# Moving two down products behind the last heads' turn and giving the last feed-forward half pass eight PSUM banks

## The chip, the cores and the metric

The kernel runs on one core of one Trainium2 chip. The metric is the device time of one execution in microseconds; before the change the median of three runs is 909.75 us (908.82 to 911.7).

## The reference

One layer of a hybrid model over `x` of 2 batches x 512 tokens x 256 channels in float32, four residual blocks in a row:

```python
x = x + attn_a(layernorm(x))   # state-space block
x = x + ffn(layernorm(x))      # feed-forward, first time
x = x + attn_b(layernorm(x))   # 16 heads, top 64 keys of each query, softmax
x = x + ffn(layernorm(x))      # the same feed-forward, second time
```

The feed-forward is a dense layer with a routed low-rank part. For each token the router takes the two largest of 8 experts; both experts share `W1` and `W2` and have rank-16 additions of their own:

```python
probs = softmax(x @ Wr + br); w, idx = top_k(probs, 2)
base_h1 = x @ W1 + b1                                  # 256 -> 1024
t1 = einsum('td,erd->ter', x, A1)                      # ranks in, 8 experts x 16
l1 = einsum('ter,efr->tef', t1, B1) * SCALING
ca = gelu(base_h1[:, None, :] + l1) * combine[:, :, None]
mix = ca.sum(axis=1)
t2 = einsum('tef,erf->ter', ca, A2)                    # ranks out
out = mix @ W2 + combine.sum(-1, keepdims=True) * b2 + einsum('ter,edr->td', t2, B2) * SCALING
```

## The kernel before

The core runs a state-space part, the first feed-forward, the attention and the second feed-forward. The attention goes in 32 groups of four heads and 128 queries; a Python loop over steps `k` writes out, for every engine, what stands in its queue in each step, and cross-engine order is kept by semaphores. Into these steps the feed-forward is woven. It runs in passes `r`: r=0 and r=1 are the two batches of the first feed-forward, and r=2 to r=5 are the four *half passes* of the second one, 256 tokens (two tiles of 128) each. A half pass can start only when the attention has finished its tiles. `EPILOGUE[r]` is the step in which half pass r starts, and the functions `tensor_first`, `tensor_second`, `scalar_first` and so on say which piece stands in step offset `o` (0 to 10) on which engine, ahead of or behind the attention's own pieces. Half passes start eight steps apart, so that r=5 starts at offset 8 of r=4. All groups of the attention are done by then: from there only r=4's end and r=5 are left. `halves(k)` puts the later half pass first within a step.

The pieces of a half pass, with the lines that the profile shows:

- *head turn* and *output product* (`turn_heads`, L1618; `finish`, L1627): the attention's output is transposed on TensorE, copied by ScalarE (L1866) and multiplied by `wo`; VectorE adds the residual (L2213) and takes the moments (L957 to L963), GpSimd the power -1/2 (L933), VectorE the normed rows (L970).
- *turn, router and ranks in* (`pe_turn` L764, `pe_logits` L780 and L784): the normed rows are transposed, ScalarE copies (L886), TensorE computes the logits (L780) and `t1` (L784), ScalarE copies `t1` (L892).
- *routing* (`dve_route`, L981 to L990): VectorE adds the bias and finds the two experts; TensorE spreads their indices (*index*, L797), ScalarE copies and takes the exponential (L910, L899), TensorE spreads the second expert's weight (*weights*, L810), ScalarE copies it (L917), VectorE masks `t1` with the index (L1004, L1015).
- *hidden*: for each of eight blocks `f` of 128 hidden channels a *base* (`pe_base`, L837, two matmuls), then two *slots*, one for each expert (`pe_slot`, L846), which add the low-rank part to the base in its PSUM bank. ScalarE takes the gelu after each slot (L927): the second slot needs the first one's gelus. GpSimd multiplies the second expert's activations by the weight, two blocks at a time (`pool_scale_pair`, L946).
- *ranks* (`pe_ranks`, L857): eight matmuls for each expert. VectorE masks and adds them to `t2` (L1004, L1049) and adds the experts' activations up to `mix` (`dve_mix_pair`, L1035).
- *down* (`pe_down`, L875 and L877): for each of the two token tiles, eight matmuls of `mix` and one of `t2`; VectorE writes the result into `x` (`dve_out`, L1060), and a DMA stores each tile.

PSUM has eight banks of 512 float32 values a partition. During the attention banks 0 to 5 belong to it. `RUNS` gives each pass its banks; r=2 to r=5 all use `PART`, that is banks 6 and 7 alone. A bank of `hidden` holds two blocks, so four blocks are in flight and block `f` waits for the second gelus of block `f-4`. Both token tiles of a down lie in the two halves of bank 7, and VectorE takes them out only when both are finished. Each queue runs in order; the half passes in `QUICK` (r=4 and r=5) have their pieces closer together.

A float32 matmul instruction shows as two records in the trace, so one down of nine matmuls has 18 records.

Of the kernel before, what the change touches and what calls it, by code (L numbers as in the profile page):

```python
# [643 lines left out]
class Ffn:  # L644
# [142 lines left out]
    def ranks_in(self, r):  # L787
        own = self.bank(r, "logits")
        return self.T.ps[:, own[1], :] if r < BATCH else self.T.ps[:, own[0], HALF:SEQ]

# [23 lines left out]
    def hidden_bank(self, r, f):  # L814
        own = self.bank(r, "hidden")
        if r >= BATCH:
            return self.T.ps[:, own[f // 2 % 2], (f % 2) * HALF:(f % 2 + 1) * HALF]
        return self.T.ps[:, own[f % len(own)], :]

    def pe_base(self, pe, r, f):  # L820
        T, xT, n = self.T, self.xT(r), len(self.bank(r, "hidden"))
        if r >= BATCH:
            if f % 2 == 0:
                if f >= 4:
                    pe.wait_ge(self.s_g[1], r * FT + f - 2)
                elif f == 0:
                    pe.wait_ge(self.s_wT, r + 1)
                else:
                    pe.wait_ge(self.s_x, self.tiles_until(r))
        elif f >= n:  # L830
            pe.wait_ge(self.s_g[1], r * FT + f - n + 1)
        elif f == 0 and self.bank(r, "hidden") == self.bank(r, "weights"):
            pe.wait_ge(self.s_wT, r + 1)
        elif r and self.shares(r, "hidden"):
            pe.wait_ge(self.s_x, r * TPB)
        for k in range(KD):
            pe.matmul(self.hidden_bank(r, f), T.w1[:, k, f * P:(f + 1) * P], xT[:, k, :], stop=False,  # L837
                      start=(k == 0 and (r < BATCH or f % 2 == 0)), skip_group_check=True)
# [10 lines left out]
    def pe_ranks(self, pe, r, s, part=range(FT)):  # L849
        T, out = self.T, self.T.ps[:, self.bank(r, "ranks")[s], self.cols(r)]  # L850
        pe.wait_ge(self.s_g[1], (r + 1) * FT if r < BATCH or s else r * FT + 6)
        for f in part:
            if s:
                pe.wait_ge(self.s_sc, self.sums_until(r) + (f + 1 if r < BATCH else f // 2 + 1))
            else:
                pe.wait_ge(self.s_g[0], r * FT + f + 1)
            last = pe.matmul(out, T.w2a[:, f, DM:DM + P], self.act(r, s, f), start=(f == 0), stop=(f == FT - 1))  # L857
        if f == FT - 1:
            last.then_inc(self.s_rk[s], 1)

    def down_out(self, r, t):
        own = self.bank(r, "down")
        return self.T.ps[:, own[t % 2], 0:DM] if r < BATCH else self.T.ps[:, own[0], t * DM:(t + 1) * DM]

    def pe_down(self, pe, r, t):
        T, cols = self.T, slice(t * P, (t + 1) * P)
        out = self.down_out(r, t)
        if t >= 2:
            pe.wait_ge(self.s_x, r * TPB + t - 1)
        else:  # L870
            pe.wait_ge(self.s_mix, self.sums_until(r + 1))
            if r >= BATCH or self.bank(r, "down") == self.bank(r, "ranks"):
# [100 lines left out]
    def dve_route(self, dve, r):  # L973
        T, n = self.T, self.tiles(r)
        dve.wait_ge(self.s_lg, r + 1)
        if r:
            dve.wait_ge(self.s_ixp, r)
            dve.wait_ge(self.s_wTp, r)
        if r >= BATCH:
            dve.wait_ge(self.s_t1, r + 1)  # L980
# [74 lines left out]
    def dve_out(self, dve, r, t):  # L1055
        until = self.tiles_until(r)
        dve.wait_ge(self.s_dn, until + (t + 1 if r < BATCH else 2))
        if r >= BATCH:
# [12 lines left out]
PART = dict(turn=(6,), logits=(6,), index=(6,), weights=(6,), hidden=(6, 7), ranks=(6, 7), down=(7,))  # L1071
RUNS = [WIDE, PAIR, PART, PART, PART, PART]
FRONT = 4
# [4 lines left out]
LAST = 10  # L1078
QUICK = (4, 5)
STEPS = range(-1, max(EPILOGUE.values()) + LAST + 1)  # L1080
# [110 lines left out]
def tensor_first(F, pe, r, o):  # L1191

    if r in QUICK and o >= 4:
        if o < 6:
# [17 lines left out]
    elif o in (5, 7):  # L1212
        for f in range(2 * o - 10, 2 * o - 6):
            F.pe_slot(pe, r, f, 1)
    elif o == 8:
        F.pe_ranks(pe, r, 1)
    elif o == 10:
        F.pe_down(pe, r, 1)


def tensor_second(F, pe, r, o):

    if r in QUICK and o >= 4:
        if o < 6:
            for f in range(4 * (o - 4), 4 * (o - 4) + 4):
                F.pe_slot(pe, r, f, 1)
        elif o == 6:
            F.pe_ranks(pe, r, 1)
        elif o == 7:
            F.pe_down(pe, r, 0)  # L1230
            F.pe_down(pe, r, 1)
    elif o == 2:
# [15 lines left out]
def scalar_first(F, act, r, o):  # L1248

    if r in QUICK and o >= 4:  # L1250
        if o < 6:
# [68 lines left out]
def attention(nc, T, F, out):  # L1320
# [8 lines left out]
    with ExitStack() as ctx:  # L1329
# [658 lines left out]
        def _(pool):  # L1988
# [135 lines left out]
            for k in STEPS:  # L2124
# [436 lines left out]
```

## Time and profile before

| | |
|---|---|
| Median of three runs | 909.75 us (908.82 to 911.7) |
| The profiled execution | 917.99 us |
| Its span, first to last instruction | 916.2 us |
| TensorE busy (PE) | 752.8 us, 82% of the span |
| VectorE busy (DVE) | 554.5 us, 61% |
| ScalarE busy (ACT) | 445.0 us, 49% |
| GpSimd busy (POOL) | 317.1 us, 35% |
| Mean granted TensorE clock | 0.845 of full speed |
| Chain that ended last | PE 46%, DVE 15%, ACT 9%, issue 6% of the span |

Engine busy shares are means over the whole span; the change concerns its last 62 us. A timeline row gives the start in us from the span's start, the length of the merged group in us, engine, line and operation, what is written from what, the shapes, the count of records, and in brackets the engine's idle time just before and what ended it. Matmuls are pipelined: the last record of a group is drawn some 0.15 us longer than the distance to the next group, so distances between starts are the better measure of a group's cost. In window rows PEclk is the granted clock, 1.00 for 2.4 GHz and 0.50 for 1.2 GHz.

### The profile page before, as it was taken

What the parts mean: (1) busy time and instruction counts of PE and PEld (TensorE: products, weight loads), DVE (VectorE), ACT (ScalarE), POOL (GpSimd) and SP (SyncE); (2) the same over time, 40 slices, a digit from 0 to 9 for tenths busy, and PEclk for the clock granted to TensorE, in tenths of its full rate; (3) what the DMA queues carried; (4) which work ended last, traced back from release to release, by engine and by line L of the source; (5) the groups of instructions that cost most, each with busy time, mean ns of one, the idle gap of its engine ahead of it and who ended that gap; (6) DMA issues with size and microseconds to landing.
All of it is one profiled execution on the core that took longest, in us unless ns stands there. A gap on an engine that the chain in (4) does not pass through costs nothing.

```text
span 916.2 us, 13703 instructions
## 1 busy us (share of the span) xinstructions
PE 752.8 (82%) x4052; PEld 492.7 (54%) x4052; DVE 554.5 (61%) x1711; ACT 445.0 (49%) x1307; POOL 317.1 (35%) x906
## 2 busy tenths in 40 slices
PE   0867786858996899879699789988899888989788
PEld 0425533535464543456455465656566565667566
DVE  1555544554144215998877878886989977881312
ACT  0332233211401338846557566888656986545031
POOL 2131302321401035743544536455333645433011
PEclk9977888987997989989768875977887788779979
DMA  9000000000000000000000000000000000000000
GB/s 331 21 1 1 1 1 1 0 1 0 0 1 1 3 1 1 2 1 3 1 2 2 4 2 3 2 2 2 1 14 3 1 3 1 14 2 1 13 1 11
DMA packets 7112, 10.34 MB, mean 11 GB/s; under 512 B 1216, under 2 KB 5952, under 8 KB 7008
## 3 DMA queue, kind: packets, MB, share of 16 engines
q1 hardware_dynamic: 7008, 9.23, 2.9%
q8 instruction: 32, 0.52, 0.2%
q14 instruction: 72, 0.59, 0.2%
HBM read 8.13 MB, written 1.05 MB: 10 GB/s over the span
## 4 chain that ended last, share of the span: by engine, by line
PE 46%; DVE 15%; ACT 9%; issue 6%; DVEq 0%; POOL 0%; ACTq 0%
PE ps L875 6%; PE ps L837 6%; PE ps L857 4%; PE ps L1743 4%; ACT a_junk L1916 4%; PE ps L846 4%; PE ps L1687 3%; PE ps L1554 3%; PE ps L1763 2%; DVE a_below L2303 2%; DVE a_below L2296 2%; DVE a_y L2258 2%; DVE a_m L2301 2%; PE ps L1748 2%; PE ps L784 1%
## 5 line engine op out<-in xcount | busy, mean ns | idle before, releaser
L1916 ACT ACTIVATE a_junk<-a_y,a_thr 128x260 bf16<-128x260 f32 (+3 forms) x256 | 141.6, 566 | 0.0
L1939 ACT ACTIVATE a_prT<-ps 128x256 f32<-128x256 f32 (+3 forms) x128 | 48.7, 432 | 56.3 <-PE ps L1748 56.3
L837 PE MATMUL ps<-xnT,w 128*128 128x256 f32 (+1 forms) x192 | 67.3, 496 | 2.2 <-ACT wk L927 1.3
L846 PE MATMUL ps<-f_tm,b1l 128*128 128x256 f32 (+1 forms) x192 | 65.4, 470 | 4.1 <-ACT wq L927 2.0
L2296 DVE SCALAR_TENSOR_TENSOR a_below<-a_y,a_thr 128x260 f32<-128x260 f32 (+3 forms) x128 | 65.2, 551 | 0.5 <-DVE xn L2364 0.5
L2258 DVE TENSOR_SCALAR_CACHE_REDUCE a_y<-ps,a_little 128x260 f32<-128x260 f32 (+3 forms) x64 | 33.4, 552 | 45.7 <-PE ps L1690 38.7
L2303 DVE MATCH_REPLACE8 a_below<-a_m,a_below 128x260 f32<-128x260 f32 (+3 forms) x128 | 60.7, 485 | 0.0
L2093 POOL TENSOR_TENSOR a_place<-a_rank,a_c 128x60 f32<-128x60 f32 x32 | 11.8, 368 | 138.1 <-ACT a_junk L1916 128.0
L2351 DVE TENSOR_SCALAR a_mb<-a_y,a_thr,a_lift 128x260 bf16<-128x260 f32 (+3 forms) x128 | 51.2, 465 | 12.6 <-ACT a_flags L1924 11.6
L2305 DVE MAX8 a_m<-a_below 128x8 f32<-128x260 f32 (+3 forms) x128 | 57.0, 490 | 0.0
L2301 DVE MAX8 a_m<-a_below 128x8 f32<-128x260 f32 (+3 forms) x128 | 57.0, 488 | 0.0
L837 PEld LDWEIGHTS ps<-xnT,w 128*128 128x128 f32 x192 | 39.8, 213 | 23.7 <-issue 14.9
L1916 ACT ACTIVATION_READ_ACCUMULATOR a_junk<-a_y,a_thr 128x1 f32 x256 | 51.8, 202 | 0.0
L846 PEld LDWEIGHTS ps<-f_tm,b1l 128*128 128x128 f32 x192 | 36.2, 197 | 21.1 <-issue 11.0
L2258 DVE TENSOR_SCALAR_CACHE_REDUCE a_y<-ps,f_aT 128x260 f32<-128x260 f32 (+3 forms) x64 | 33.5, 551 | 17.6 <-PE ps L1690 12.5
L1932 ACT ACTIVATE a_tailT<-ps 16x128 f32<-16x128 f32 x32 | 8.5, 265 | 68.7 <-PE ps L1730 68.7
L1687 PE MATMUL ps<-f_aT 32*128 32x260 f32 (+3 forms) x128 | 31.0, 566 | 11.0 <-DVE a_y L2258 11.0
L240 PE MATMUL ps<-ident,xn 128*128 128x128 f32 x32 | 7.0, 389 | 37.0 <-DVE xn L227 36.3
L875 PE MATMUL ps<-w2a,f_aT 128*128 128x256 f32 x128 | 32.0, 407 | 5.5 <-DVE f_tm L1049 3.9
L1743 PE MATMUL ps<-f_aT 32*128 32x128 f32 x320 | 32.7, 342 | 4.3 <-ACT a_prT L1939 4.3
L1916 ACT ACTIVATE a_junk<-a_y,f_aT 128x260 bf16<-128x260 f32 (+3 forms) x64 | 35.5, 570 | 0.0
L1916 ACT ACTIVATE a_junk<-a_y,a_little 128x260 bf16<-128x260 f32 (+3 forms) x64 | 35.4, 563 | 0.0
(353 smaller groups left out, 1806.7 us busy)
## 6 DMA issues: line engine op xcount, KB each, us to landing
w2a<-in_w2a SPq DMA_DIRECT2D x1, 1536.0 KB, 13.4
w_in<-in_w_in SPq DMA_DIRECT2D x1, 1288.0 KB, 9.1
x<-in_x SPq DMA_DIRECT2D x1, 1024.0 KB, 5.2
w<-in_w SPq DMA_DIRECT2D x1, 1024.0 KB, 11.9
out<-x SPq DMA_DIRECT2D x8, 128.0 KB, 1.8
w_out<-in_w_out SPq DMA_DIRECT2D x1, 512.0 KB, 10.1
b1l<-in_b1l SPq DMA_DIRECT2D x1, 512.0 KB, 12.5
wq<-in_wq SPq DMA_DIRECT2D x1, 512.0 KB, 8.9
```

Of the source, the lines that this page charges most:

```text
L837: pe.matmul(self.hidden_bank(r, f), T.w1[:, k, f * P:(f + 1) * P], xT[:, k, :], stop=False, start=(k == 0 and (r < BATCH or f % 2 == 0)), ...
L846: pe.matmul(self.hidden_bank(r, f), T.b1l[:, f * P:(f + 1) * P], self.tm[:, s, self.cols(r)], start=False, stop=True, skip_group_check=Tru ...
L875: pe.matmul(out, self.act(r, 0, f)[:, cols], T.w2a[:, f, 0:DM], start=(f == 0), stop=False)
L1687: pe.matmul(banks(g, u), qT[own, mq, t * P:(t + 1) * P], kT[own, half, 0:top], start=True, stop=False, skip_group_check=True)
L1743: pe.matmul(ps[:, TB[u % 2], j * P:(j + 1) * P], ops[b].kT[own, half, j * P:(j + 1) * P], ops[b].qT[own, mq, t * P:(t + 1) * P], start=(j ...
L1916: act.activation(junk[:, u % 2, 0:width(g)], y[:, g % YR, u, 0:width(g)], ACT.Sign, bias=bias(u), scale=-1.0, accum_out=out[:, g % 2, u:u ...
L2258: dve.tensor_scalar(y[:, g % YR, u, 0:scored(g)], banks(g, u), ops[b].shift[:, t, h:h + 1], None, ALU.add, ALU.max, accum_out=ymax[:, g % ...
L2296: dve.scalar_tensor_tensor(z, yu, thr2[:, q, u:u + 1], yu, ALU.is_lt, ALU.mult).then_inc(s_low, 1)
L2301: dve.max(m16[:, q, u, 0:8], z).then_inc(s_low, 1)
L2303: dve.match_replace(z, m16[:, q, u, 0:8], z, SENT).then_inc(s_low, 1)
L2305: dve.max(m16[:, q, u, 8:16], z).then_inc(s_m16, 1)
L2351: dve.tensor_scalar(mb[:, q, u, 0:wd], y[:, g % YR, u, 0:wd], thr[:, q, 0, u:u + 1], lift[:, q, u:u + 1], ALU.is_lt, ALU.add).then_inc(s_m ...
```

## The change

Four things are done, all at the end of the program.

1. r=4's two downs (offset 7 before) stand at offsets 9 and 10: the first follows r=5's output product, the second stands behind r=5's first four bases. r=4's outputs on VectorE move from offset 8 to offset 10, which is ahead of r=5's routing.
2. r=5 has banks of its own, `ALONE`: hidden in 4, 5, 2, 3 (all eight blocks at once), logits and ranks in 0 and 1, the downs in 6 and 7, one tile each.
3. r=5's bases no longer wait for the weights: four stand behind the router, two behind the index, two behind the weights. All 8 first slots come then, all 8 second ones, ranks, downs.
4. Waits fall away: r=5's routing no longer waits for ScalarE's copy of `t1`, ranks not for the last gelus, each down matmul waits for its own pair of `mix` alone, and an output for its own tile.

The core of the diff:

```diff
-RUNS = [WIDE, PAIR, PART, PART, PART, PART]
+ALONE = dict(turn=(6,), logits=(0, 1), index=(6,), weights=(6,), hidden=(4, 5, 2, 3), ranks=(0, 1), down=(6, 7))
+RUNS = [WIDE, PAIR, PART, PART, PART, ALONE]
...
-QUICK = (4, 5)
+QUICK, FINAL = 4, 5
...
     def pe_ranks(self, pe, r, s, part=range(FT)):
-        pe.wait_ge(self.s_g[1], (r + 1) * FT if r < BATCH or s else r * FT + 6)
+        if r != FINAL:
+            pe.wait_ge(self.s_g[1], (r + 1) * FT if r < BATCH or s else r * FT + 6)
...
         if t >= 2:
             pe.wait_ge(self.s_x, r * TPB + t - 1)
-        else:
+        elif r != FINAL:
             pe.wait_ge(self.s_mix, self.sums_until(r + 1))
...
         for f in range(FT):
+            if r == FINAL:
+                pe.wait_ge(self.s_mix, self.sums_until(r) + f // 2 + 1)
             pe.matmul(out, self.act(r, 0, f)[:, cols], T.w2a[:, f, 0:DM], start=(f == 0), stop=False)
...
 def tensor_first(F, pe, r, o):
-    if r in QUICK and o >= 4:
+    if r == FINAL:
+        if o == 2:
+            F.pe_turn(pe, r)
+            F.pe_logits(pe, r)
+            for f in range(4):
+                F.pe_base(pe, r, f)
+        elif o == 3:
+            F.pe_index(pe, r)
+            F.pe_base(pe, r, 4)
+            F.pe_base(pe, r, 5)
+            F.pe_weights(pe, r)
+            F.pe_base(pe, r, 6)
+            F.pe_base(pe, r, 7)
+        elif o == 4:
+            for s in range(2):
+                for f in range(FT):
+                    F.pe_slot(pe, r, f, s)
+        elif o == 5:
+            F.pe_ranks(pe, r, 0)
+            F.pe_ranks(pe, r, 1)
+        elif o == 6:
+            F.pe_down(pe, r, 0)
+            F.pe_down(pe, r, 1)
+    elif r == QUICK and o >= 4 and o < 8:
...
 def tensor_second(F, pe, r, o):
-        elif o == 7:
-            F.pe_down(pe, r, 0)
-            F.pe_down(pe, r, 1)
...
 def vector_first(F, dve, r, o):
+    if r == FINAL and o >= 4:
+        if o == 5:
+            F.dve_ranks_first(dve, r)
+            for j in range(4):
+                F.dve_mix_pair(dve, r, j)
+            F.dve_ranks_second(dve, r)
+        elif o == 6:
+            F.dve_out(dve, r, 0)
+            F.dve_out(dve, r, 1)
...
 def vector_second(F, dve, r, o):
-        elif o == 8:
+        elif o == 10:
             F.dve_out(dve, r, 0)
             F.dve_out(dve, r, 1)
```

TensorE's queue after the attention's last transpose (L1707), before. L875 and L877 are r=4's downs, L1618 the head turn, L1627 the output product:

```order
L1707 MATMUL ps<-ident,a_ohT 128x128 [waits a_ohT,a_ob]
L875 MATMUL ps<-w2a,wq 128x256 [waits f_t2,f_mix]
L875 MATMUL ps<-w2a,wq 128x256 x3
L875 MATMUL ps<-w2a,xnT 128x256 x4
L877 MATMUL ps<-b2l,f_tm 128x256 [waits f_t2]
L875 MATMUL ps<-w2a,wq 128x256 [waits f_t2,f_mix]
L875 MATMUL ps<-w2a,wq 128x256 x3
L875 MATMUL ps<-w2a,xnT 128x256 x4
L877 MATMUL ps<-b2l,f_tm 128x256 [waits f_t2]
L1618 MATMUL ps<-ident,xn 128x128 [waits f_t20,a_prod,a_on]
L1618 MATMUL ps<-ident,xn 128x128 x3
L1627 MATMUL ps<-wo,xn 128x256 [waits a_oT]
```

The same place now (L1751 the last transpose, L1662 the head turn, L1671 the output product, L878 and L880 a down, L764 r=5's turn):

```order
L1751 MATMUL ps<-ident,a_ohT 128x128 [waits a_ohT,a_ob]
L1662 MATMUL ps<-ident,xn 128x128 [waits f_t20,a_prod,a_on]
L1662 MATMUL ps<-ident,xn 128x128 x3
L1671 MATMUL ps<-wo,xn 128x256 [waits a_oT]
L1671 MATMUL ps<-wo,xn 128x256 x3
L878 MATMUL ps<-w2a,wq 128x256 [waits f_t2,f_mix]
L878 MATMUL ps<-w2a,wq 128x256 x3
L878 MATMUL ps<-w2a,xnT 128x256 x4
L880 MATMUL ps<-b2l,f_tm 128x256 [waits f_t2]
L764 MATMUL ps<-ident,xn 128x128 [waits f_xn]
```

The turn and the product have passed both downs, and one down stands between the product and r=5's turn. Next TensorE's queue at r=5's router, index and weights, before:

```order
L780 MATMUL ps<-w_ra,xnT 128x8 x3
L784 MATMUL ps<-xnT,w_ra 128x256 x2
L797 MATMUL ps<-ident_b,f_idb 128x128 [waits f_t1,f_idb]
L797 MATMUL ps<-ident_b,f_idb 128x128 x3
L810 MATMUL ps<-ident,f_ex 128x128 [waits f_ix,f_ex]
L810 MATMUL ps<-ident,f_ex 128x128
L837 MATMUL ps<-xnT,w 128x256 [waits f_wT]
L837 MATMUL ps<-xnT,w 128x256 x3
L846 MATMUL ps<-f_tm,b1l 128x256 [waits f_tm] x2
```

and now:

```order
L780 MATMUL ps<-w_ra,xnT 128x8 x3
L784 MATMUL ps<-xnT,w_ra 128x256 x2
L837 MATMUL ps<-xnT,w 128x256 x8
L878 MATMUL ps<-w2a,wq 128x256 [waits f_t2,f_mix]
L878 MATMUL ps<-w2a,wq 128x256 x3
L878 MATMUL ps<-w2a,xnT 128x256 x4
L880 MATMUL ps<-b2l,f_tm 128x256 [waits f_t2]
L797 MATMUL ps<-ident_b,f_idb 128x128 [waits f_t1,f_idb]
L797 MATMUL ps<-ident_b,f_idb 128x128 x3
L837 MATMUL ps<-xnT,w 128x256 x4
L810 MATMUL ps<-ident,f_ex 128x128 [waits f_ix,f_ex]
L810 MATMUL ps<-ident,f_ex 128x128
```

Eight matmuls of bases and the second down are between ranks-in (L784) and index (L797), four of bases between index and weights (L810), and no base waits. VectorE's queue from the last normalise (L2364) to the routing, before (L1060 are r=4's outputs, L2213 the residual, L970 the normed rows, L981 the start of the routing):

```order
L2364 TENSOR_TENSOR xn<-ps,a_rinv 128x4x16 [waits a_dve]
L1060 SCALAR_TENSOR_TENSOR x<-ps,f_w,x 128x256 [waits a_on,a_dve,f_xa,f_dn]
L1060 SCALAR_TENSOR_TENSOR x<-ps,f_w,x 128x256 [waits f_xa,f_dn]
L2213 TENSOR_TENSOR x<-ps,x 128x2x256 [waits a_f,a_oa]
...
L970 TENSOR_SCALAR xn<-x,ln_mv,ln_r 128x256 [waits f_rstd]
L970 TENSOR_SCALAR xn<-x,ln_mv,ln_r 128x256
L981 TENSOR_TENSOR f_lg<-ps,rows 128x16 [waits f_wTp,f_t1,f_ixp,f_lg]
```

and now:

```order
L2408 TENSOR_TENSOR xn<-ps,a_rinv 128x4x16 [waits a_dve]
L2257 TENSOR_TENSOR x<-ps,x 128x2x256 [waits a_on,a_dve,a_f,a_oa]
...
L973 TENSOR_SCALAR xn<-x,ln_mv,ln_r 128x256 [waits f_rstd]
L973 TENSOR_SCALAR xn<-x,ln_mv,ln_r 128x256
L1063 SCALAR_TENSOR_TENSOR x<-ps,f_w,x 128x256 [waits f_xa,f_dn] x2
L984 TENSOR_TENSOR f_lg<-ps,rows 128x16 [waits f_wTp,f_ixp,f_lg]
```

r=4's two outputs have gone behind the residual and the normed rows and stand directly ahead of the routing.

## Rows read from the trace of the kernel before

**Rows 1.** Chain that ended last, from 820 us: shares of its lines.
```profile
by line: PE ps L875 14.7%; PE ps L837 13.1%; PE ps L857 11.7%; PE ps L846 9.1%; issue 7.8%; PE ps L1743 4.7%; ACT L927 2.6%; ACT a_prT L1939 2.2%; ACT wq L927 2.2%; PE ps L1627 2.1%; PE ps L784 2.0%; PE ps L780 1.9%; PE ps L877 1.8%; ACT xn
```

**Rows 2.** Timeline of TensorE, 854 to 880 us (start, length, engine, line, operation).
```profile
854.26 0.27 PE L1707 MATMUL ps<-ident,a_ohT 128*128 128x128 f32 x1
855.61 1.96 PE L875 MATMUL ps<-w2a,wq 128*128 128x256 f32 x8 [1.07 <-DVE f_tm L1049]
...
859.57 1.89 PE L875 MATMUL ps<-w2a,wq 128*128 128x256 f32 x8
...
863.45 0.60 PE L1618 MATMUL ps<-ident,xn 128*128 128x128 f32 x4
864.74 1.99 PE L1627 MATMUL ps<-wo,xn 128*128 128x256 f32 x8 [0.69 <-ACT xn L1866]
870.11 0.86 PE L764 MATMUL ps<-ident,xn 128*128 128x128 f32 x4 [3.38 <-DVE xn L970]
871.66 1.88 PE L780 MATMUL ps<-w_ra,xnT 128*128 128x8 f32 x8 [0.69 <-ACT xnT L886]
873.40 2.05 PE L784 MATMUL ps<-xnT,w_ra 128*128 128x256 f32 x4
877.12 0.61 PE L797 MATMUL ps<-ident_b,f_idb 128*128 128x128 bf16 x4 [1.67 <-DVE f_idb L989]
878.52 1.22 PE L810 MATMUL ps<-ident,f_ex 128*128 128x128 f32 x4 [0.79 <-ACT f_ex L899]
```

**Rows 3.** The same timeline, 880 to 907 us.
```profile
880.22 3.78 PE L837 MATMUL ps<-xnT,w 128*128 128x256 f32 x8 [0.47 <-ACT f_wT L917]
...
884.91 1.89 PE L837 MATMUL ps<-xnT,w 128*128 128x256 f32 x8
886.63 3.09 PE L846 MATMUL ps<-f_tm,b1l 128*128 128x256 f32 x12
...
905.05 1.97 PE L875 MATMUL ps<-w2a,wq 128*128 128x256 f32 x8 [1.18 <-DVE f_tm L1049]
```

**Rows 4.** Timeline of VectorE, 855 to 914 us.
```profile
855.59 0.22 DVE L2364 TENSOR_TENSOR xn<-ps,a_rinv 128x64 f32<-128x64 f32 x1
...
866.84 0.69 DVE L2213 TENSOR_TENSOR x<-ps,x 128x512 f32<-128x512 f32 x1 [2.31 <-PE ps L1627]
...
876.00 0.17 DVE L981 TENSOR_TENSOR f_lg<-ps,rows 128x16 f32<-128x16 f32 x1 [5.62 <-ACT f_t L892]
...
879.93 0.42 DVE L1015 TENSOR_TENSOR f_tm<-f_tm 128x256 f32<-128x256 f32 x1
...
903.97 0.48 DVE L1004 SCALAR_TENSOR_TENSOR f_tm<-f_idxT,cols,ps 128x256 f32<-128x256 bf16 x1 [0.62 <-issue]
...
913.10 0.88 DVE L1060 SCALAR_TENSOR_TENSOR x<-ps,f_w,x 128x256 f32<-128x256 f32 x2 [8.19 <-PE ps L877]
```

**Rows 5.** Windows: stretch, length, busy of PE, PEld, DVE, ACT, POOL, PEclk.
```profile
867.00:870.00 3.00, 0.00 (x0) 0.00 (x0) 2.06 (x8) 0.00 (x0) 0.73 (x1) 1.00 0.00 0
872.00:874.00 2.00, 2.00 (x10) 1.91 (x10) 0.00 (x0) 0.00 (x0) 0.00 (x0) 0.50 0.00 0
884.00:886.00 2.00, 2.00 (x10) 1.70 (x10) 0.00 (x0) 0.84 (x2) 0.00 (x0) 0.93 0.00 0
797.50:799.00 1.50, 1.50 (x12) 1.38 (x11) 1.50 (x5) 1.32 (x8) 0.04 (x1) 0.99 0.52 174
799.00:801.00 2.00, 1.14 (x3) 0.34 (x1) 1.19 (x7) 0.83 (x4) 1.75 (x5) 0.50 0.00 1
```

**Rows 6.** Timeline of TensorE at r=4's router, 797 to 800 us.
```profile
797.60 1.06 PE L780 MATMUL ps<-w_ra,xnT 128*128 128x8 f32 x8
798.51 1.63 PE L784 MATMUL ps<-xnT,w_ra 128*128 128x256 f32 x4
```

**Rows 7.** Timeline of ScalarE, 880 to 886 us.
```profile
880.18 1.28 ACT L927 ACT_TABLE_LOAD   x1
885.11 0.84 ACT L927 ACTIVATE wq<-ps,cols 128x256 f32<-128x256 f32 x2 [3.64 <-PE ps L846]
```

**Rows 8.** Timeline of GpSimd, 889 to 891 us.
```profile
889.54 1.27 POOL L946 TENSOR_TENSOR wk<-wk,f_wT 128x512 f32<-128x512 f32 x1 [19.93 <-ACT wk L927]
```

More of the change, by code:

```diff
@@ L788, in ranks_in @@
         own = self.bank(r, "logits")
-        return self.T.ps[:, own[1], :] if r < BATCH else self.T.ps[:, own[0], HALF:SEQ]
+        return self.T.ps[:, own[1], self.cols(r)] if len(own) > 1 else self.T.ps[:, own[0], HALF:SEQ]
     def pe_index(self, pe, r):
@@ L816, in hidden_bank @@
         if r >= BATCH:
-            return self.T.ps[:, own[f // 2 % 2], (f % 2) * HALF:(f % 2 + 1) * HALF]
+            return self.T.ps[:, own[f // 2 % len(own)], (f % 2) * HALF:(f % 2 + 1) * HALF]
         return self.T.ps[:, own[f % len(own)], :]
@@ L822, in pe_base @@
         if r >= BATCH:
-            if f % 2 == 0:
+            if f % 2 == 0 and n == 2:
                 if f >= 4:
@@ L862, in down_out @@
         own = self.bank(r, "down")
-        return self.T.ps[:, own[t % 2], 0:DM] if r < BATCH else self.T.ps[:, own[0], t * DM:(t + 1) * DM]
+        return self.T.ps[:, own[t % 2], 0:DM] if len(own) > 1 else self.T.ps[:, own[0], t * DM:(t + 1) * DM]
     def pe_down(self, pe, r, t):
@@ L978, in dve_route @@
             dve.wait_ge(self.s_wTp, r)
-        if r >= BATCH:
+        if r >= BATCH and r != FINAL:
             dve.wait_ge(self.s_t1, r + 1)
@@ L1056, in dve_out @@
         until = self.tiles_until(r)
-        dve.wait_ge(self.s_dn, until + (t + 1 if r < BATCH else 2))
+        dve.wait_ge(self.s_dn, until + (t + 1 if len(self.bank(r, "down")) > 1 else 2))
         if r >= BATCH:
@@ L1214, in tensor_first @@
             F.pe_slot(pe, r, f, 1)
-    elif o == 8:
+    elif o == 8 and r < QUICK:
         F.pe_ranks(pe, r, 1)
@@ L1221, in tensor_second @@
 def tensor_second(F, pe, r, o):
-    if r in QUICK and o >= 4:
+    if r == FINAL:
+        return
+    if r == QUICK and 4 <= o < 8:
         if o < 6:
@@ L1248, in scalar_first @@
 def scalar_first(F, act, r, o):
-    if r in QUICK and o >= 4:
+    if r == FINAL and o >= 4:
+        if o == 4:
+            for s in range(2):
+                for f in range(FT):
+                    F.act_gelu(act, r, f, s)
+    elif r == QUICK and o >= 4:
         if o < 6:
@@ L1264, in scalar_second @@
 def scalar_second(F, act, r, o):
-    if r in QUICK and o >= 4:
+    if r == FINAL and o >= 4:
+        return
+    if r == QUICK and o >= 4:
         if o < 6:
@@ L1279, in vector_first @@
 def vector_first(F, dve, r, o):
-    if r in QUICK and o >= 4:
+    if r == FINAL and o >= 4:
+        if o == 5:
[6 more added lines that the diff above has]
+            F.dve_out(dve, r, 1)
+    elif r == QUICK and o >= 4:
         if o == 7:
@@ L1296, in vector_second @@
 def vector_second(F, dve, r, o):
-    if r in QUICK and o > 4:
+    if r == FINAL and o > 4:
+        return
+    if r == QUICK and o > 4:
         if o == 6:
@@ L1301, in vector_second @@
             F.dve_mix_pair(dve, r, 1)
-        elif o == 8:
+        elif o == 10:
             F.dve_out(dve, r, 0)
@@ L2148, in _ @@
                         F.pool_rstd(pool, r)
-                    elif r in QUICK and 5 <= o <= 6:
+                    elif r >= QUICK and 5 <= o <= 6:
                         F.pool_scale_pair(pool, r, 2 * (o - 5))
                         F.pool_scale_pair(pool, r, 2 * (o - 5) + 1)
-                    elif r not in QUICK and o in (5, 7):
+                    elif r < QUICK and o in (5, 7):
                         F.pool_scale_pair(pool, r, o - 5)
```

## The prediction

> **What bounds the kernel now.** I read the page first: TensorE (PE in the rows) is busy 82% of the span and holds most of the chain that ended last. Then I read that chain in order of time, because the diff touches only the third and the fourth half pass of the feed-forward (r=4 and r=5), which lie at the end. From 854 us on nothing else is left to run; the chain goes through TensorE and, between its pieces, through short trips to ScalarE, VectorE and GpSimd [rows 1]. So each idle gap of TensorE after 854.5 is a loss on the path, and its records are worth their length. The timeline of TensorE shows both [rows 2, 3]: gaps of 1.07 (downs waiting for the ranks' sum), 0.69, 3.38 (the normalisation), 0.69, 1.67 (routing on VectorE), 0.79 and 0.47. In the hidden stage, x12 rows of 3.09 stand where eight records take 1.72 and twelve would take 2.75, twice 0.35 of waiting for gelus; then 1.18 ahead of the last downs. Together 10.6 us. The windows show the second loss: the granted clock is 1.00 while the engine idles at 867, 0.50 (the 1.2 GHz level of the two) in the routing, and back at 1.00 (2.4 GHz) near 884 [rows 5]. At the low level eight records of the bases took 3.78 instead of 1.89 [rows 3]. Against rows at the high level it cost 1.85 in router and ranks-in (871.66 to 875.45, against 0.91 for the router at the high level and 1.03 for four full records, half of 1.72 and the drain), 0.6 in the weights (1.22 against the head turn's 0.60), 0.26 in the transposes (0.86 against 0.60) and 1.9 in the bases: 4.6 us [rows 2, 3, 6].
>
> The profiled execution took 917.99 us, its span 916.2, so 1.8 lie around it; the median of the runs shown is 909.75, 8.2 lower. I work out the profiled tail and take the same difference off the median.
>
> **The change, part by part.** I follow the path from the last normalise, which ends at 855.81 [rows 4].
>
> *Head turn first.* Its transposes waited behind both downs until 863.45. Now they wait only for the normalise: start 855.9, 7.55 earlier. Transposes to VectorE's residual is 3.39 (863.45 to 866.84), so the residual starts at 859.3, and the normed rows let TensorE go 3.27 later (866.84 to 870.11), at 862.55. The price is a wait of 1.4 instead of 1.07 ahead of the turn.
>
> *First down of r=4 into the normalisation's gap.* Its 18 records take 3.9 (859.57 to 863.45). The output product issues until 857.2 + 1.73 = 858.9, so the down holds the engine until 862.8: the 3.38 gap is full and the turn of r=5 is 0.25 late. Nothing else waits for it.
>
> *Routing with bases and the second down.* Transposes to router took 1.55 here, partly at the low clock; the head turn's 1.29 at the high one is nearer: router at 864.1. Another half pass had the router's eight small records at 1.00: 0.91 from first to next [rows 6]. Four ranks-in records take 0.87, half of the 1.72 of eight. Then 16 records of bases (3.45) and the second down (3.9): until 873.4 with the drain. On VectorE the two outputs of r=4 now stand ahead of the routing, wait for this down, and the routing is queued behind them: 0.04 + 0.88 for the outputs, then 1.12 from routing to index (876.00 to 877.12). The index starts at 875.5 instead of 877.1. So of the downs' 7.8 us and the gaps, only 1.6 has been gained so far; TensorE has 3.45 of bases behind it, though, and stands idle 2.1 in the place of 1.67.
>
> *Rest of the half pass.* From the index: 0.45, bases 1.73, weights 0.43 (four such records warm, as the transposes), bases 1.73: 4.3. Gelu inputs wait for the masked ranks, which came 3.2 behind the index (877.12 to 880.35), so they are hidden. The table load of 1.28 follows the weights' copy [rows 7] and ends near 880.1, behind bases until 879.8 and ahead of the first gelu: hidden, else up to 1.3. Then 32 slot records at 0.216, 6.9; with all hidden banks apart no base waits for a gelu. Gelus take 0.42 each [rows 7], as long as a slot's two records, so ScalarE keeps pace and the second slots do not wait. Ranks 6.9: the second set needs GpSimd's four products at 1.27 [rows 8]. The first pair of second gelus ends near 885.3, so they run from 885.4 to 890.5; TensorE asks for the first at 890.2 and for the last at 892.8. Hidden; without that cover up to 1.3. The downs (7.8) start right behind: the 1.18 wait for the ranks' sum shrinks to nothing, as the sum is now asked for by the ninth matmul alone, and VectorE has it 1.0 after the last ranks (903.97 to 904.90 before), while eight matmuls take 3.45. 875.5 + 4.3 + 6.9 + 6.9 + 7.8 + 0.15 = 901.6. With a bank of its own for each tile the first output runs beside the second down, so one of 0.48 remains: 902.1, against 913.98. At the high clock throughout the tail is 11.9 us shorter.
>
> *Clock.* The tail has no 3.38 gap any more, but three waits of 1.4, 0.7 and 2.1. Rows speak against taking these as harmless: near 799 the clock fell in a stretch in which TensorE was never idle (1.50 of 1.50), in the middle of router and ranks-in [rows 5, 6]. On the other side the engine waited 1.07 near 855 and 3.38 near 867 before any fall of this tail [rows 2]. So the bounds are 0 and, with no reason that excludes more, the doubling of everything in rival C; the nearest figure is what this tail lost before, 4.6. A spell that covers eight full records costs 1.9 [rows 3]. I take one to two spells, 2.7 us, since the wait for the index is longer than any but the 3.38 one. That leaves 9.2.
>
> The Trainium skill (TensorE: Matmul & The Clock Gate, HAM oscillation) has it that pauses of TensorE above a certain length bring the half clock, and advises against them. By it all three waits here would be too short and the sum 11.9; the rows near 799 disagree, since no pause came before that fall.
>
> Forecast: 918.0 - 9.2 = 908.8 profiled, 900.5 for the median.
>
> **Rivals.**
> A. *The clock stays up.* For it: the downs fill the long gap. Against: the fall near 799 [rows 5]. Time 909.75 - 11.9 = 897.9.
> B. *The clock is low for as long as before.* A fall in the wait ahead of the head turn makes product and first down slow, or one at the router lasts through the bases. Cost 4.6 to 6: 909.75 - 11.9 + 4.6 to 6 = 902.5 to 903.9. Against: long filled stretches follow, and in one such stretch (880 to 884) it rose before.
> C. *Slower than before.* The clock falls in the 1.4 us wait and does not rise until the weights. From the product on 1.73 + 3.9 + 0.43 + 0.9 + 0.87 + 3.45 + 3.9 + 0.45 + 1.73 = 17.4 us of high-clock work then take twice as long: 17.4 - 11.9 = 5.5 slower, 915. It decides at 11.9 us of such work. Against: 5.6 us of unbroken full records stand at its start.
> D. *The wide stage does not close.* Slots wait for gelus, ranks for GpSimd, downs for sums; the gaps of before (0.7 + 1.18) come back, with table load and products uncovered (1.3 + 1.3), beside my 2.7 of clock: 4.5 worse, 905. Against: the counts above, each of which has some slack.
>
> **How the numbers follow.** Forecast (one to two spells with 0.5 to either side, 7.8 to 10.5 faster, 899.3 to 902.0) 0.58; A 0.19; B 0.13; D 0.05; C 0.03; 0.02 for anything else. The range leaves out C and D, and with a median that moves by about a microsecond (908.82 to 911.7) goes from 897.3 to 904. About 0.3%, 2.7 us, is what a measurement of this kernel can tell from no change: faster 0.94, same 0.03, slower 0.03.
>
> **What would show it.** Right: no gap above 0.5 between the output product and r=5's turn; the residual some 7.5 us earlier than before, counted from the normalise; one gap of about 2.1 ahead of the index, ended by VectorE; then no idle of TensorE over 0.3 until the last down. Windows of that tail at 1.00 but for one or two stretches. Wrong: clock 0.50 across bases and second down (B, C); idle before ranks or downs released by GpSimd or VectorE (D); a start of the tail that differs from 854.5 would mean the attention moved, which the order excludes as a planned effect.

## The result and the profile after

Over 20 runs of each kernel the change takes the median from 913.83 to 906.57 us; the ratio is 0.9908, with a 95% interval of 0.9885 to 0.9931. That is faster by 6.3 to 10.5 us, 8.4 in the middle: clear of the noise, and well under 2%. The forecast had 9.2 of 909.75, a ratio of 0.990. The forecast time, 900.5, and its range, 897.3 to 904.0, are wrong: the kernel before itself came out 4 us above the three runs that were shown.

The profiled execution of the changed kernel took 902.43 us, its span 900.6. The first and the last of the following rows of VectorE bound the *tail*, which I count from the end of the last normalise to the end of the last output:

```profile
850.43 0.22 DVE L2408 TENSOR_TENSOR xn<-ps,a_rinv 128x64 f32<-128x64 f32 x1
...
868.46 0.87 DVE L1063 SCALAR_TENSOR_TENSOR x<-ps,f_w,x 128x256 f32<-128x256 f32 x2 [10.76 <-PE ps L880]
869.25 0.16 DVE L984 TENSOR_TENSOR f_lg<-ps,rows 128x16 f32<-128x16 f32 x1
...
898.00 0.48 DVE L1063 SCALAR_TENSOR_TENSOR x<-ps,f_w,x 128x256 f32<-128x256 f32 x1 [3.40 <-PE ps L880]
```

From 850.65 to 898.48 are 47.83 us, where it was 855.81 to 913.98, or 58.17 [rows 4]: 10.3 less. The other 5.2 us between the two spans lie ahead of the tail, in work that the change does not touch. The two middle rows show the order that the change made: the routing (L984) stands directly behind r=4's outputs, which waited for the second down.

TensorE in the same stretch, start and length in us, idle time in brackets:

```profile
850.72 0.66 PE L1662 MATMUL ps<-ident,xn 128*128 128x128 f32 x4 [1.33 <-DVE xn L2408]
852.06 1.99 PE L1671 MATMUL ps<-wo,xn 128*128 128x256 f32 x8 [0.69 <-ACT xn L1910]
853.89 1.89 PE L878 MATMUL ps<-w2a,wq 128*128 128x256 f32 x8
...
857.77 0.60 PE L764 MATMUL ps<-ident,xn 128*128 128x128 f32 x4
859.06 1.06 PE L780 MATMUL ps<-w_ra,xnT 128*128 128x8 f32 x8 [0.69 <-ACT xnT L889]
...
870.36 0.40 PE L797 MATMUL ps<-ident_b,f_idb 128*128 128x128 bf16 x4 [1.93 <-DVE f_idb L992]
870.59 2.68 PE L837 MATMUL ps<-xnT,w 128*128 128x256 f32 x8
873.07 1.06 PE L810 MATMUL ps<-ident,f_ex 128*128 128x128 f32 x4
873.92 2.46 PE L837 MATMUL ps<-xnT,w 128*128 128x256 f32 x8
876.22 7.07 PE L846 MATMUL ps<-f_tm,b1l 128*128 128x256 f32 x32
...
890.03 1.89 PE L878 MATMUL ps<-w2a,wq 128*128 128x256 f32 x8
```

The 3.38 gap of [rows 2] is gone: the first down (853.89) ends where the turn (L764) starts. Of the seven gaps before the hidden stage four are left. Behind the index (870.36) there is no bracket at all: 32 slot records stand as one group of 7.07, where [rows 3] shows groups that wait for gelus, and the downs start at 890.03 without the 1.18 wait. The groups of 2.68, 1.06 and 2.46 behind the index are longer than their kind (1.95, 0.61 and 1.89 where the clock stayed up, in the run with the routing first below); the windows say why:

```profile
868.00:871.00 3.00, 1.07 (x8) 0.64 (x8) 1.81 (x11) 0.21 (x1) 0.00 (x0) 1.00 0.26 87
871.00:872.00 1.00, 1.00 (x6) 0.83 (x5) 0.41 (x3) 0.49 (x2) 0.00 (x0) 0.83 0.00 0
872.00:874.00 2.00, 2.00 (x8) 1.72 (x8) 1.97 (x6) 0.00 (x0) 0.00 (x0) 0.50 0.04 8
874.00:875.50 1.50, 1.50 (x6) 1.26 (x6) 0.17 (x1) 1.32 (x2) 0.00 (x0) 0.64 0.00 0
876.00:883.00 7.00, 7.00 (x34) 6.17 (x33) 0.00 (x0) 5.58 (x14) 1.28 (x2) 1.00 0.00 0
```

The third number from the right is the granted clock. It falls near 871.7, 1.3 us behind the end of the wait for the index, and is back near 875.1: one short stretch at the low level, a *spell* as the prediction calls it, in place of the long one from 870.6 to 884.3 before [rows 5]. Its cost can be read between two starts: from the index to the first slot are 876.22 - 870.36 = 5.86 us here and 4.18 where the clock stayed up (873.82 to 878.00 with the routing first), so 1.7.

### The profile page after: what moved, and what is told of

It reads as the page before. It is cut to its first block, busy times and chain, and to the rows that moved or that the text cites. A ratio compares the mean times of both kernels' runs of the same rounds, so it can differ in the third digit from the quotient of the medians.

```text
span 900.6 us, 13698 instructions
## 1 busy us (share of the span) xinstructions
PE 745.1 (83%) x4052; PEld 489.2 (54%) x4052; DVE 556.2 (62%) x1711; ACT 444.8 (49%) x1307; POOL 319.4 (35%) x906
## 4 chain that ended last, share of the span: by engine, by line
PE 48%; DVE 15%; ACT 8%; issue 5%; DVEq 1%; POOL 0%; ACTq 0%
PE ps L837 6%; PE ps L878 6%; PE ps L846 5%; PE ps L858 4%; PE ps L1787 4%; PE ps L1731 4%; ACT a_junk L1960 3%; PE ps L1598 3%; PE ps L1807 2%; DVE a_below L2340 2%; DVE a_below L2347 2%; DVE a_m L2345 2%; DVE a_y L2302 2%; PE ps L1792 2%; DVE a_mb L2395 1%
## 5 line engine op out<-in xcount | busy, mean ns | idle before, releaser
L837 PE MATMUL ps<-xnT,w 128*128 128x256 f32 (+1 forms) x192 | 71.2, 521 | 1.0 <-ACT wk L930 0.5
L837 PEld LDWEIGHTS ps<-xnT,w 128*128 128x128 f32 x192 | 42.9, 230 | 23.3 <-issue 14.9
L878 PE MATMUL ps<-w2a,f_aT 128*128 128x256 f32 x128 | 33.6, 422 | 5.5 <-DVE f_tm L1052 3.9
L233 POOL TENSOR_TENSOR ln_r<-ln_ve,half 128x4 f32<-128x4 f32 x4 | 4.3, 1080 | 87.8 <-DVE ln_ve L221 87.8
```

## The experiments

Each run's tail is measured as above. The intervals of the ratios overlap from one edit to the next, so the edits are told apart by their tails, one or two profiles each. The filler and the late bases ran once each and have no ratio.

**The changed kernel again**, no edit.

> The changed kernel once more, as the measure for the other runs on this chip. Both theories agree on it: ratio to the kernel before near 0.991, tail (from the end of the last normalise on VectorE to the end of the last output) near 47.8 us against 58.2 before. On the missed absolute time: if the level of both kernels moves from one execution to the next, and the three runs shown for the kernel before merely lay low, then the kernel before has a median of 912 to 916 here and the changed one of 904 to 908. If the change itself was worth less than worked out while the level stands still, the kernel before is near 909.8 and the changed one near 906.

Ratio 0.9874 (0.9836 to 0.9912), medians 903.63 against 915.87; tail 47.83 again. The kernel before lies 6 us above the 909.75 of the first three runs, as the first of the two expectations has it; the changed one stays 12 below it, a little under the 904 to 908 that were named.

**Only the downs moved**, in the kernel before:

```diff
 def tensor_second(F, pe, r, o):
-        elif o == 7:
+        elif o == 7 and r == 5:
             F.pe_down(pe, r, 0)
             F.pe_down(pe, r, 1)
+        elif o == 9 and r == 4:
+            F.pe_down(pe, r, 0)
+        elif o == 10 and r == 4:
+            F.pe_down(pe, r, 1)
...
 def vector_second(F, dve, r, o):
-        elif o == 8:
+        elif o == (10 if r == 4 else 8):
```

> From the kernel before, only the move of the third half pass's downs and outputs; the last half pass keeps its two banks and its old order. Theory 1 (TensorE's queue bounds the tail; each part is worth the idle time it fills): index 16.3 us behind the normalise instead of 21.3, the rest as before (34.4 at the high clock, 36.9 as profiled), so a tail of 50.6 to 53.1, 5 to 7.6 shorter than before. Theory 2 (the move of the downs into the normalisation's gap is where the gain comes from, the banks are small change): a tail of 48 to 49. Theory 3 (what was won is the clock, not the idle time): tail 58.2 minus at most 4.6, if its windows stand at 1.00.

Ratio 0.9928 (0.9891 to 0.9965). The tail is 902.43 + 0.88 - 851.58 = 51.7, within theory 1's 50.6 to 53.1:

```profile
851.35 0.23 DVE L2368 TENSOR_TENSOR xn<-ps,a_rinv 128x64 f32<-128x64 f32 x1
...
902.43 0.88 DVE L1060 SCALAR_TENSOR_TENSOR x<-ps,f_w,x 128x256 f32<-128x256 f32 x2 [8.19 <-PE ps L877]
```

```profile
867.82 0.40 PE L797 MATMUL ps<-ident_b,f_idb 128*128 128x128 bf16 x4 [1.94 <-DVE f_idb L989]
869.01 1.09 PE L810 MATMUL ps<-ident,f_ex 128*128 128x128 f32 x4 [0.79 <-ACT f_ex L899]
870.57 2.97 PE L837 MATMUL ps<-xnT,w 128*128 128x256 f32 x8 [0.47 <-ACT f_wT L917]
```

The index comes 16.2 us behind the normalise; from there the old gaps stand as before (1.94, 0.79, 0.47, and 1.18 ahead of the last downs). Theory 2 falls. Theory 3 falls too: 6.4 us are gained, more than the 4.6 that the clock cost before, and the clock still fell once (low from 869.2 to 872.6).

**Only the banks and the bases**, the downs back in their old place:

```diff
 def tensor_first(F, pe, r, o):
-    elif o == 10:
+    elif o == 10 and r < QUICK:
         F.pe_down(pe, r, 1)
...
 def tensor_second(F, pe, r, o):
...
             F.pe_ranks(pe, r, 1)
+        elif o == 7:
+            F.pe_down(pe, r, 0)
+            F.pe_down(pe, r, 1)
...
-    elif o == 9:
+    elif o == 9 and r < QUICK:
         F.pe_down(pe, r, 0)
...
 def vector_second(F, dve, r, o):
-        elif o == 10:
+        elif o == 8:
             F.dve_out(dve, r, 0)
```

> From the changed kernel, only the third half pass's downs and outputs back in their old place, ahead of the head turn. Theory 1: the turn of the last half pass starts 14.3 us behind the normalise as before, bases cover the routing so that the index comes at 20.9 at the high clock, and 26.6 follow: a tail of 47.5 at the high clock and up to 50.5 with the clock's losses, so the banks and the bases alone give 8 to 10.6 of the 10.3 and the downs' move adds only 1 to 2 on top. Theory 2: only 2 to 4 us shorter than before, 54 to 56.

Ratio 0.9934 (0.9894 to 0.9973), tail 904.63 + 0.48 - 854.67 = 50.4, at the upper end of theory 1's 47.5 to 50.5, since the 3.38 gap and the fall of the clock at its end are back. The split came out less even than worked out: the banks alone give 7.7 where 8 to 10.6 were named, and the downs' move adds 2.6 on top, not 1 to 2.

```profile
854.44 0.23 DVE L2411 TENSOR_TENSOR xn<-ps,a_rinv 128x64 f32<-128x64 f32 x1
...
904.63 0.48 DVE L1063 SCALAR_TENSOR_TENSOR x<-ps,f_w,x 128x256 f32<-128x256 f32 x1 [3.40 <-PE ps L880]
```

```profile
868.97 0.76 PE L764 MATMUL ps<-ident,xn 128*128 128x128 f32 x4 [3.38 <-DVE xn L973]
870.42 1.88 PE L780 MATMUL ps<-w_ra,xnT 128*128 128x8 f32 x8 [0.69 <-ACT xnT L889]
872.15 2.05 PE L784 MATMUL ps<-xnT,w_ra 128*128 128x256 f32 x4
873.99 4.84 PE L837 MATMUL ps<-xnT,w 128*128 128x256 f32 x16
878.67 0.39 PE L797 MATMUL ps<-ident_b,f_idb 128*128 128x128 bf16 x4
```

```profile
866.00:869.50 3.50, 0.53 (x4) 0.40 (x4) 2.29 (x8) 0.00 (x0) 0.73 (x1) 1.00 0.00 0
869.60:876.00 6.40, 5.71 (x19) 4.87 (x18) 1.03 (x9) 0.98 (x2) 0.00 (x0) 0.50 0.00 0
```

Here the wait for the routing is wholly hidden behind bases (no bracket at L797), as VectorE's outputs are out of its way. So the parts overlap: 6.4 alone and 7.7 alone make 10.3 together, not 14.2. The rows place the missing 3.8, by an estimate:

- Some 1.7 is idle time. The banks alone fill the wait of 1.67 ahead of the index; on top of the moved downs they do not, because there the outputs hold up the routing and the wait stands at 1.93.
- Some 2.0 is the clock. It cost 4.9 before, 1.5 with the downs alone, 3.1 with the banks alone and 1.7 with both, taking each group at the low level against its kind at the high one: 3.4 and 1.8 gained alone, 3.2 together.

**The routing ahead of the outputs** on VectorE:

```diff
 def vector_second(F, dve, r, o):
-        elif o == 10:
-            F.dve_out(dve, r, 0)
-            F.dve_out(dve, r, 1)
...
     elif o == 3:
+        if r == FINAL:
+            F.dve_out(dve, QUICK, 0)
+            F.dve_out(dve, QUICK, 1)
         F.dve_weights(dve, r)
```

> From the changed kernel, VectorE's two outputs of the third half pass behind the routing of the last one instead of ahead of it. Theory 1: the idle time of 1.93 us of TensorE ahead of the index goes, as the indices are there long before the second down ends; tail 47.8 - 1.9 = 45.9, and up to 1.6 less again if the clock does not fall behind that wait any more. Rival: the outputs now delay the masked ranks (0.9 us) and the slots wait for these, nothing gained, 47.8. By their number the rest of the queue covers them: bases, weights and bases take 4.3 behind the index, masked ranks came 3.0 behind it.

Ratio to the kernel before 0.9834 (0.978 to 0.9887), tail 899.79 + 0.48 - 856.23 = 44.0, that is 3.8 less than the changed kernel's: the wait of 1.93, the clock's 1.7, and 0.2 that I do not place. The tail is now 14.1 shorter than before the change, as much as the two parts gave alone.

```profile
856.00 0.23 DVE L2408 TENSOR_TENSOR xn<-ps,a_rinv 128x64 f32<-128x64 f32 x1
...
899.79 0.48 DVE L1063 SCALAR_TENSOR_TENSOR x<-ps,f_w,x 128x256 f32<-128x256 f32 x1 [3.40 <-PE ps L880]
```

```profile
873.39 0.59 PE L880 MATMUL ps<-b2l,f_tm 128*128 128x256 f32 x2
873.82 0.39 PE L797 MATMUL ps<-ident_b,f_idb 128*128 128x128 bf16 x4
874.05 1.95 PE L837 MATMUL ps<-xnT,w 128*128 128x256 f32 x8
```

```profile
856.00:900.50 44.50, 42.10 (x204) 36.48 (x204) 12.04 (x37) 10.67 (x23) 5.69 (x5) 1.00 0.03 9
```

The index stands without a wait behind the down, and the clock is 1.00 over the whole tail. The rival had the outputs delay the slots; they did not: the slots follow the last bases without a wait (876.27, 878.00).

**Bases behind the weights** (banks kept):

```diff
             F.pe_logits(pe, r)
-            for f in range(4):
-                F.pe_base(pe, r, f)
         elif o == 3:
             F.pe_index(pe, r)
-            F.pe_base(pe, r, 4)
-            F.pe_base(pe, r, 5)
             F.pe_weights(pe, r)
-            F.pe_base(pe, r, 6)
-            F.pe_base(pe, r, 7)
+            for f in range(FT):
+                F.pe_base(pe, r, f)
```

> From the changed kernel, the eight bases of the last half pass stand together behind the weights instead of in the routing's gaps; the banks stay its own. Theory 1: index 3.45 earlier (16.25 behind the normalise), then 1.40 to the weights instead of the bases' 2.6, all eight bases behind them with nothing to wait for: 47.3 at the high clock, 1.0 more than the changed kernel's 46.2, and 48.9 with one fall of the clock. Rival (bases in the gaps are what the gain rests on): the whole 3.45 come back, 51 or more.

Tail 895.77 + 0.48 - 847.43 = 48.8, 1.0 more than with the bases in the gaps, as worked out. With the outputs ahead of the routing the bases fill no gap of their own: the wait ahead of the index is 1.94 either way. What they fill is 0.79.

**Filler work ahead of the index**:

```diff
         elif o == 3:
+            for _ in range(4):
+                pe.matmul(F.T.ps[:, 3, 0:DM], F.T.w2a[:, 0, DM:DM + P], F.T.w2a[:, 0, 0:DM], start=True, stop=True,
+                          skip_group_check=True)
             F.pe_index(pe, r)
```

> From the changed kernel, with four matmuls on weights that nobody reads, into a free bank, ahead of the index, where TensorE waits 1.93 us. They take 1.72 and so add work without adding time. Theory 1: the fall of the clock at the index (one spell, 1.6 us) came of that wait; with the engine busy the clock stays at 1.00 and the tail is 46.2 with the wait for VectorE unchanged. Rival: the fall comes of what stands ahead (transposes, router) or falls by itself; tail 47.8 and the clock falls at the same place.

```profile
851.96 0.23 DVE L2411 TENSOR_TENSOR xn<-ps,a_rinv 128x64 f32<-128x64 f32 x1
...
897.87 0.48 DVE L1063 SCALAR_TENSOR_TENSOR x<-ps,f_w,x 128x256 f32<-128x256 f32 x1 [3.40 <-PE ps L880]
```

```profile
869.79 1.89 PE L1205 MATMUL ps<-w2a 128*128 128x256 f32 x8
871.89 0.40 PE L797 MATMUL ps<-ident_b,f_idb 128*128 128x128 bf16 x4 [0.21 <-DVE f_idb L992]
872.12 1.95 PE L837 MATMUL ps<-xnT,w 128*128 128x256 f32 x8
```

```profile
868.00:872.00 4.00, 3.79 (x20) 3.00 (x19) 1.82 (x11) 0.00 (x0) 0.00 (x0) 1.00 0.14 45
872.00:876.00 4.00, 4.00 (x24) 3.61 (x23) 2.54 (x8) 2.13 (x4) 0.00 (x0) 1.00 0.08 24
```

Tail 897.87 + 0.48 - 852.19 = 46.2, 1.7 less than the changed kernel's, with more work in it and the index at the same distance (19.7). The clock does not fall in this one profile, nor in three others whose index stands without a wait (the routing first twice, and the next run); with the banks alone it had fallen before, at the 3.38 gap. It falls in all five profiles that have the wait. So the wait of 1.93 is what the clock fell for in the changed kernel, and the price of the fall is 1.7.

**The downs in pieces, in every gap**, on top of the routing first. `pe_down` takes a range of its nine matmuls; r=4's downs get bank 3 and so no longer wait for `t2` at their start, and the last two bases wait for r=4's outputs:

```diff
-RUNS = [WIDE, PAIR, PART, PART, PART, ALONE]
+RUNS = [WIDE, PAIR, PART, PART, dict(PART, down=(3,)), ALONE]
...
-            if r >= BATCH or self.bank(r, "down") == self.bank(r, "ranks"):
+            if r < QUICK and (r >= BATCH or self.bank(r, "down") == self.bank(r, "ranks")):
                 pe.wait_ge(self.s_t2, r + 1)
...
 def tensor_first(F, pe, r, o):
             F.pe_turn(pe, r)
+            F.pe_down(pe, QUICK, 1, range(3, 4))
...
+            pe.wait_ge(F.s_x, F.tiles_until(r))
             F.pe_base(pe, r, 6)
...
+    elif r == QUICK and o == 8:
+        F.pe_down(pe, r, 0, range(3, 4))
+    elif r == QUICK and o == 10:
+        F.pe_down(pe, r, 1, range(4, FT + 1))
...
 def tensor_second(F, pe, r, o):
+        elif o == 7:
+            F.pe_down(pe, r, 0, range(3))
+    elif r == QUICK and o == 8:
+        F.pe_down(pe, r, 0, range(4, FT + 1))
+        F.pe_down(pe, r, 1, range(3))
...
```

> From the kernel with the routing ahead of the outputs (tail 44.05), the third half pass's downs cut into pieces and put into every gap: three matmuls ahead of the head turn, one between head turn and output product, the rest of the first down and three of the second in the normalisation's gap, one between turn and router, the last five behind the bases; its downs get bank 3 for themselves and the last two bases wait for its outputs. Theory 1: everything before the last normalise's end costs nothing, index at 15.6 instead of 17.6, tail 42.0 to 42.4, ratio to the kernel before near 0.982. Rival: the three matmuls hold up the head turn, or the waits cost as much as they fill: 43.5 or more.

Ratio to the kernel before 0.9813 (0.9767 to 0.986), tail 898.77 + 0.48 - 857.10 = 42.15: within theory 1's 42.0 to 42.4. The index comes 15.7 behind the normalise (15.6 worked out). The 1.9 between this run and the routing first rests on the tails alone.

```profile
855.67 1.46 PE L880 MATMUL ps<-w2a,wq 128*128 128x256 f32 x6
857.16 0.66 PE L1677 MATMUL ps<-ident,xn 128*128 128x128 f32 x4
857.66 0.60 PE L880 MATMUL ps<-w2a,wq 128*128 128x256 f32 x2
858.51 1.99 PE L1686 MATMUL ps<-wo,xn 128*128 128x256 f32 x8 [0.25 <-ACT xn L1925]
...
872.81 0.39 PE L797 MATMUL ps<-ident_b,f_idb 128*128 128x128 bf16 x4
```

```profile
856.88 0.22 DVE L2423 TENSOR_TENSOR xn<-ps,a_rinv 128x64 f32<-128x64 f32 x1
...
898.77 0.48 DVE L1067 SCALAR_TENSOR_TENSOR x<-ps,f_w,x 128x256 f32<-128x256 f32 x1 [3.40 <-PE ps L884]
```

**Five more profiles of known kernels**, for the absolute time: the kernel before three times, the changed one and the routing first once each.

> The kernel before, once more with a profile. The absolute time was missed though the tail came out as worked out. Theory 1: the 850 us ahead of the tail, which no part of the change touches, take some microseconds more or less from one execution to the next, with the time that the clock stands low in them; then this profile has the same tail as the first one (58.2, up to 2 less if the clock falls for less), while the last normalise ends anywhere from 848 to 858, later where the clock was low for longer. Rival: the attention is slowed or sped by the changed end of the program; then the last normalise ends at 855.8 again, within 1.

> The kernel before, a third profile. Two of it had the last normalise end at 855.8 and 856.7, the changed kernel at 850.7 and 849.1, the kernel with the routing first at 856.2. Theory 1 (it is the execution): the end of the normalise lies somewhere from 847 to 858 and goes with the time that the clock stood low ahead of it, by 0.3 us for each microsecond. Rival (it is the kernel): 855.8 to 856.7 again.

> The changed kernel, a third profile. Theory 1: tail 47.8 (46.2 where the clock happens not to fall), the end of the normalise anywhere from 847 to 858. Rival: 849 to 851 again.

> The kernel with the routing first, a second profile. Theory 1: tail 44.05, the end of the normalise anywhere from 847 to 858. Rival: 856.2 again.

> The kernel before, a fourth profile, with the same two expectations as the third: anywhere from 847 to 858 if it is the execution, 855.8 to 856.7 if it is the kernel.

The rows of the last normalise and the last outputs in the kernel before, second profile:

```profile
856.49 0.23 DVE L2364 TENSOR_TENSOR xn<-ps,a_rinv 128x64 f32<-128x64 f32 x1
...
913.79 0.88 DVE L1060 SCALAR_TENSOR_TENSOR x<-ps,f_w,x 128x256 f32<-128x256 f32 x2 [8.19 <-PE ps L877]
```

and in the fourth:

```profile
846.53 0.23 DVE L2364 TENSOR_TENSOR xn<-ps,a_rinv 128x64 f32<-128x64 f32 x1
...
903.84 0.88 DVE L1060 SCALAR_TENSOR_TENSOR x<-ps,f_w,x 128x256 f32<-128x256 f32 x2 [8.19 <-PE ps L877]
```

| Profile | Normalise ends | Tail | Span, mean granted clock |
|---|---|---|---|
| before, first | 855.8 | 58.2 | 916.2, 0.845 |
| before, second | 856.7 | 58.0 | 916.9, 0.840 |
| before, third | 849.0 | 58.0 | 909.2, 0.850 |
| before, fourth | 846.8 | 58.0 | 906.9, 0.853 |
| changed, first | 850.7 | 47.8 | 900.6, 0.856 |
| changed, second | 849.1 | 47.8 | 899.0, 0.854 |
| changed, third | 848.7 | 47.8 | 898.7, 0.856 |
| routing first | 856.2 | 44.0 | 902.4, 0.845 |
| routing first, second | 847.8 | 44.0 | 894.0, 0.857 |

The tail of a kernel repeats within 0.25 us. What stands ahead of it ends anywhere in 10 us, in one and the same kernel (the fourth profile's 846.8 is even just outside the 847 to 858 that were named). The kernel before (846.8 to 856.7) and the routing first (847.8 and 856.2) rule out the rival that it is the kernel; the changed kernel's three lie too close together to tell. Nor is it the chip: the profiles come from more than one, but 29 executions of the kernel before on a single chip go from 909.3 to 922.4.

Most of it goes with the clock. Added up from the traces, the clock stood at the low level for 252.6 us ahead of the last normalise in the fourth profile of the kernel before, and for 279.9 in the second: 27 us more for an end 10.0 us later. Over all fourteen profiles it is 0.35 us for each microsecond, where 0.3 was expected, with up to 2 us to either side that the clock does not explain. What decides for how long the clock stands low in an execution's first 850 us was not tried and stays open.

## Why the prediction was right and wrong

*What bounds the tail: right.* Six further edits, five of them of TensorE's queue and one of VectorE's, gave tails inside the bounds worked out ahead from TensorE's gaps, or within 0.3 us of them.

*Head turn, first down: right.* The residual starts 3.5 behind the normalise (3.5 worked out), the turn of r=5 7.1 behind it (7.0).

*Index: right.* 19.7 behind the normalise, worked out 19.7 (875.5 less 855.8), with a wait of 1.93 ended by VectorE where 2.1 was expected. Here the prediction saw the wait that the change makes and took it as given; the run with the routing first shows that it cost 3.8 with the clock, over a third of what the change brought.

*Rest of the half pass: right.* Index to last output 28.1, less the clock's 1.7 is 26.4, against 26.6. Table load, gelus, products and the ranks' sum were all hidden. Rival D, which had them uncovered, is out.

*The clock: right in kind, too large in size.* The term was 2.7, one to two spells; every profile of the changed kernel has one spell, 1.7. That the wait for the index brings it, as the prediction guessed, is shown by the filler and by the routing first. By the rule of the Trainium skill that the prediction quotes (TensorE: Matmul & The Clock Gate, HAM oscillation) none of the three waits would have been long enough and the tail would have been 46.3; the profiles have 47.8, and the measurement decides. Rivals A, B and C are out in every profile taken: the clock falls once, for 3.4 us, against 13.7 before.

Two readings behind this term were off. The old cost of the clock was put at 4.6; the index (0.61 against 0.40 later) and the first slots (1.12 between starts against 0.87) add 0.5. And the fall near 799 behind unbroken work, the evidence against harmless waits, is not the rule at its place: there too a wait stood shortly ahead, if one of only 0.36 (ended at 795.65), and of the thirteen other profiles two have the fall there, while in eleven it comes about 1 us behind the wait of 1.85 to 1.87 ahead of r=4's index.

*Sum of the tail: 10.3 measured, 9.2 forecast.* The 1.1 is the clock's term (1.0) and the stretch behind the index, 26.4 for 26.6; the shorter wait ahead of the index gave nothing, since the index came when it was forecast.

*The absolute time: wrong, and that is the step that failed.* "I work out the profiled tail and take the same difference off the median" took the 909.75 of three runs for the level, and the range allowed "a median that moves by about a microsecond". Over 20 runs the median of the kernel before is 913.83, 4.1 higher, over the 29 of the next comparison 915.87, and single executions go from 908.7 to 922.4. A sign stood in plain sight: the profiled execution, at 917.99, was 8.2 above the shown median, and the prediction named that distance and moved on. The four profiles of the kernel before show that the part ahead of the tail moves by 10 us at an unchanged tail.

Of the 6.1 us between forecast and result, 4.1 are the level. The other 2.0 are the difference of the medians, 7.3 where 9.2 was forecast. Twenty runs of each do not resolve that: the interval of 6.3 to 10.5 holds the 9.2, and the 10.3 of the tails as well, and the forecast ratio, 0.990, lies inside the measured one.

The level also bears on two of the prediction's signs. A start of the tail other than 854.5 "would mean the attention moved"; it came at 849.4, but the kernel before has it anywhere from 845.5 to 855.4. And 906.57 lies nearest to rival D's 905, by chance: D's sign, idle time ahead of ranks or downs, is in no profile of the changed kernel.

## What to carry to other kernels

At a program's end, where one engine's queue bounds the time, list its gaps and pack work that is ready into them, piece by piece. Then look at what the packed work's readers stand ahead of on the other engines: two outputs placed ahead of a short routing cost 3.8 us, beside a gain of 10.3. A wait can cost nearly its length once more in the granted clock behind it (1.7 for 1.93 here), so filling it, even with work nobody needs, may pay. And judge the level of a time by its spread over executions: if a profiled run is far from a median of three, the median is not the level.

## What was not expected of the hardware

A wait of TensorE of 1.93 or 1.94 us ahead of the index was followed by a fall of the clock, 1.3 us behind its end, in all five profiles that have one (three of the changed kernel, the downs alone, the bases late). A wait of 1.33 ahead of the head turn with a second of 0.69 close behind was not, in eight profiles, nor was one of 0.21 behind 1.7 us of filler. In the five profiles with the wait of 3.38 (the kernel before four times, the banks alone) the fall came from 0.1 us ahead of its end to 0.7 behind it.

The length of one wait does not decide alone. Ahead of the tail the fourteen traces have 136 waits of 1.7 to 1.9 us that begin and end at the full clock, and in 44 of them the clock fell within 2 us of the end. So what the filler shows holds for its place, and whether another wait costs clock has to be read from the windows behind it. What tells them apart was not tried.
